# One column operation per slot, between two links of the running sums, in the two SAGE layers of a graph network kernel

## Chip, core and metric

The kernel runs on one core of one Trainium2 chip. The metric is the device time of one execution in microseconds (us); lower is better. A column operation here is a VectorE (DVE) instruction over one tile of 128 partitions by 128 elements; a wide operation covers seven such tiles (128 by 896).

## Reference, cut to what matters

A graph of 50,000 nodes with 50,000 edges sorted by destination goes through three SAGE layers and then two attention layers. The change touches the phases that the kernel calls layers 1 and 2 (the reference's weights `W1` and `W2`). Each needs, for every node, the sum of its neighbours' rows plus its own row:

```
def sage_gcn(h, W, b):
    agg = jax.ops.segment_sum(h[edge_src], edge_dst, num_segments=N)
    agg = (agg + h) * inv[:, None]
    return agg @ W + b
h = sage_gcn(feats, W0, b0)
h = jax.nn.relu(_layernorm(h, g0, be0))
h = sage_gcn(h, W1, b1)
h = jax.nn.relu(_layernorm(h, g1, be1))
```

All of it is float32. The first matrix product is made ahead of the first sum, so that the kernel sums rows of 128 (in layer 1: 132, with the node's own table index and time beside them), adds the own row, normalises, applies the next weights.

## The kernel before

Edges lie in sorted order: partition p holds 392 consecutive slots (one edge or padding each). They are worked off in NU = 56 units of J = 7 slots. `sage_phase(layer, ...)` is run for layer 1 (`embed` true) and later for layer 2. Each is one block in which the engines run their own instruction lists, tied by semaphores:

- GpSimd (POOL) issues, for each unit, seven indirect DMAs (L927), one per slot, each of which gathers 128 rows into the ring `R` of RING = 8 units. Every fourth unit it also issues a capture (L912), an indirect DMA that writes four units of running sums out. The capture at unit 4m+3 waits for the semaphore `xe` of unit 4m, that is, for the rows `X` of that unit.
- SyncE (SP) loads the own rows `L` (3 units ahead, freed by `xe`), in layer 1 the edge messages, in layer 2 the residual `V`, and stores the results.
- VectorE (DVE) runs `sums(u)`: it waits for the unit's rows, then makes seven dependent column operations (L1010), each adding the running sum of the slot before to the slot's row where the destination is the same (`cont` is 0 or 1 per slot). Behind them two wide operations make the seven rows `X = R * lastf + L` (L1014, a multiplication by a 0-or-1 flag per slot, and L1016, the addition). The completion of L1016 raises `xe`. In the same turn of its loop the DVE then makes the variance of the unit before (L1040, L1059, L1043), scales the rows of the one before that (L1048), and in layer 1 the angles of the edge times (L1022 to L1026, three of them with two inputs in SBUF), in layer 2 the residual addition (L1033).
- ScalarE (ACT) squares `X` (L1078) as soon as `xe` is up, takes a square root (`deviation`, L1084), in layer 1 a sine (`encode`, L1118), and moves the results of TensorE out of PSUM. Square root and sine lie in different tables: the trace has an `ACT_TABLE_LOAD` ahead of each.
- TensorE (PE) transposes and multiplies; in layer 1 its PSUM banks are single, so that it waits for ScalarE.

The weighted phase of the first attention layer (`weighted_phase`, `mid` true) has, in its function `rows`, the same running sums (L1921) with a column operation per slot between them (L1951). It runs no gathers. That of the second (L1842 is its scatter on POOL, L1921, L1931 and L1933 its sums and rows) has the wide form.

Of the kernel before, what the change touches and what calls it, by code (L numbers as in the profile page):

```python
# [10 lines left out]
ALU = mybir.AluOpType  # L11
# [3 lines left out]
P = 128  # L15
J = 7
# [10 lines left out]
RING = 8  # L27
# [36 lines left out]
def fresh_semaphores(nc, st, names):  # L64
    assert len(names) <= len(st.pool), len(names)
    nc.gpsimd.sem_clear(range(st.pool[0].num, st.pool[-1].num + 1))
    nc.all_engine_barrier()
    return dict(zip(names, st.pool))
# [793 lines left out]
def sage_phase(nc, st, layer, table, self_e, out_t):  # L862
# [3 lines left out]
    embed = layer == 1  # L866
    width = W0COLS if embed else P
    slots = 1 if embed else 2
    LB, OB, NB, AHEAD, EB, VB = 4, 4, 4, 3, 4, 4
# [3 lines left out]
    s = fresh_semaphores(nc, st, names)  # L873
# [9 lines left out]
    with ExitStack() as ctx:  # L883
        sb = lambda n, sh, d=F32: ctx.enter_context(nc.sbuf_tensor(f"{n}_{st.phase}", sh, d))
        R = sb("R", [P, RING, J, width])
        L = sb("L", [P, LB, UW])
        X = sb("X", [P, NB, UW])
# [13 lines left out]
        wide = lambda ap: ap.rearrange("p (j d) -> p j d", d=P)  # L901
        per_row = lambda ap: ap.unsqueeze(2).broadcast_to([P, J, P])
# [88 lines left out]
        @block.vector  # L991
        def _(dve):
            own = Chain(dve, s["step"])

            def sums(u):
                dve.wait_ge(*landed(u))
                if embed:
                    own.mark(nc.vector.tensor_copy(st.gl_i[:, u * J:(u + 1) * J], R[:, u % RING, :, P + 1]))
                    own.mark(nc.vector.tensor_tensor(st.rel[:, u * J:(u + 1) * J], R[:, u % RING, :, P],
                                                     st.ew[:, u * J:(u + 1) * J], ALU.subtract))  # L1000
                dve.wait_ge(ld[u % LB], 16 * (u // LB + 1))
                if u >= NB:
                    dve.wait_ge(s["tp"], 2 * (u - NB) + 2)
                for j in range(J):
                    t = u * J + j
                    if t > 0:
                        before = R[:, u % RING, j - 1, 0:P] if j else R[:, (u - 1) % RING, J - 1, 0:P]
                        row = R[:, u % RING, j, 0:P]
                        own.wait()
                        own.mark(nc.vector.scalar_tensor_tensor(row, before, st.cont[:, t:t + 1], row,  # L1010
                                                                ALU.mult, ALU.add))
                own.wait()
                x = wide(X[:, u % NB, :])
                own.link(nc.vector.tensor_tensor(x, R[:, u % RING, :, 0:P], per_row(st.lastf[:, u * J:(u + 1) * J]),  # L1014
                                                 ALU.mult))
                nc.vector.tensor_tensor(x, x, wide(L[:, u % LB, :]), ALU.add).then_inc(s["xe"], 1)  # L1016

            def angles(u):
                a, r = ang[:, u % 2, :, :], st.rel[:, u * J:(u + 1) * J]
                if u >= 2:  # L1020
                    dve.wait_ge(s["tenc"], u - 1)
                own.link(nc.vector.tensor_tensor(a, r.unsqueeze(2).broadcast_to([P, J, TD]),  # L1022
                                                 st.wt[:, :].unsqueeze(1).broadcast_to([P, J, TD]), ALU.mult))
                own.link(nc.vector.tensor_tensor(a, a, st.bt[:, :].unsqueeze(1).broadcast_to([P, J, TD]), ALU.add))
                own.link(nc.vector.tensor_scalar(turn[:, :, :], a, MAGIC, None, ALU.add))
                nc.vector.scalar_tensor_tensor(a, turn[:, :, :], MAGIC, a, ALU.subtract, ALU.subtract  # L1026
                                               ).then_inc(s["ang"], 1)
                dve.wait_ge(s["ang"], u + 1)

            def with_x(u):  # L1030
                dve.wait_ge(s["o2"], 2 * u + 2)
                dve.wait_ge(x_in[u % VB], 16 * (u // VB + 1))
                nc.vector.tensor_tensor(O2[:, u % OB, :], O2[:, u % OB, :], V[:, u % VB, :], ALU.add  # L1033
                                        ).then_inc(s["tx"], 1)

            def variance(u):
                dve.wait_ge(s["sq"], u + 1)
                if u >= 2:
                    dve.wait_ge(s["sd"], u - 1)
                own.mark(nc.vector.tensor_reduce(ve[:, u % 2, :], wide(SQ[:, u % 2, :]), AX.X, ALU.add))  # L1040

            def variance_of_mean(u):
                nc.vector.scalar_tensor_tensor(ve[:, u % 2, :], ve[:, u % 2, :], 1.0 / P,  # L1043
                                               st.eps_e[:, u * J:(u + 1) * J], ALU.mult, ALU.add
                                               ).then_inc(s["ve"], 1)

            def normalise(u):
                nc.vector.tensor_tensor(wide(X[:, u % NB, :]), wide(X[:, u % NB, :]), per_row(rs[:, u % 2, :]),  # L1048
                                        ALU.mult).then_inc(s["nm"], 1)

            for k in range(NU + 6):
                if k < NU:
                    sums(k)
                if 1 <= k <= NU:
                    variance(k - 1)
                    own.wait()
                if 2 <= k < NU + 2:
                    dve.wait_ge(s["sd"], k - 1)
                    own.link(nc.vector.reciprocal(rs[:, k % 2, :], sd[:, k % 2, :]))  # L1059
                if 1 <= k <= NU:  # L1060
                    variance_of_mean(k - 1)
                if 2 <= k < NU + 2:
                    normalise(k - 2)
                    dve.wait_ge(s["nm"], k - 1)
                if embed and k < NU:
                    angles(k)
                if not embed and k >= 6:
                    with_x(k - 6)
            nc.vector.tensor_copy(st.tail[:, :], R[:, (NU - 1) % RING, J - 1, 0:P]).then_inc(s["tail"], 1)
            dve.wait_ge(s["tail"], 1)  # L1070

        @block.scalar
        def _(act):
# [6 lines left out]
            def deviation(u):  # L1080
                act.wait_ge(s["ve"], u + 1)
                if u >= 2:
                    act.wait_ge(s["nm"], u - 1)
                act.activation(sd[:, u % 2, :], ve[:, u % 2, :], ACT.Sqrt).then_inc(s["sd"], 1)  # L1084

            def features(u):
                for h, (lo, n) in enumerate(HALVES):
                    act.wait_ge(s["tp"], 2 * u + h + 1)
                    if u >= 2:
                        act.wait_ge(s["y"], 2 * (u - 2) + h + 1)  # L1090
                    act.activation(hT[:, u % 2, lo * P:(lo + n) * P], psA[:, 2 * (u % slots) + h, 0:n * P], ACT.Relu,
                                   scale=st.gb[:, affine:affine + 1], bias=st.gb[:, affine + 1:affine + 2]
                                   ).then_inc(s["ht"], 1)
# [20 lines left out]
            def encode(u):  # L1114
                act.wait_ge(s["ang"], u + 1)
                if u >= EB:
                    act.wait_ge(s["etp"], 2 * (u - EB) + 2)
                act.activation(EA[:, u % EB, :, 0:TD], ang[:, u % 2, :, :], ACT.Sin, scale=-TWO_PI  # L1118
                               ).then_inc(s["tenc"], 1)

            def edge_features(u):
                for h, (lo, n) in enumerate(HALVES):
                    act.wait_ge(s["etp"], 2 * u + h + 1)
                    if u >= 1:
                        act.wait_ge(s["ey"], 4 * (u - 1) + 4)
                    act.activation(eaT[:, lo * P:(lo + n) * P], psA[:, 2 + h, 0:n * P], ACT.Copy
                                   ).then_inc(s["ea"], 1)
# [11 lines left out]
            for k in range(NU + 5):  # L1139
                if 4 <= k < NU + 4:  # L1140
                    features(k - 4)
                    if embed:
                        edge_features(k - 4)
                if k >= 5:
                    products_out(k - 5)
                    if not embed:
                        scaled_products_out(k - 5)
                if embed and 4 <= k < NU + 4:
                    edge_products_out(k - 4, (0, 1))
                if k < NU:  # L1150
                    squares(k)
                if 1 <= k <= NU:
                    deviation(k - 1)
                    if embed:
                        encode(k - 1)
                if embed and 4 <= k < NU + 4:
                    edge_products_out(k - 4, (2, 3))

# [1170 lines left out]
```

## Time and profile before

| | |
|---|---|
| median of 3 runs | 4759.38 us (4758.93 to 4766.97) |
| the profiled execution | 4758.77 us, span 4757.0 us |
| PE, DVE, ACT, POOL busy | 66%, 75%, 39%, 61% of the span |
| layer 1, 809 to 1392 us | DVE busy 536.84 of 583 us |
| layer 2, 1439 to 1985 us | DVE busy 442.58 of 546 us |

The profile's busy shares are averages over sixteen phases; the two that the change touches hold about a quarter of the span. In what follows times in the trace are counted from the start of the span. A row names the source line, engine, operation and tiles, out<-in. "Idle before" is the time for which the engine did nothing ahead of the instruction, and what ended it; "issue" says that nothing in the profile ended it.

### The profile page before, as it was taken

Reading aid. Unit: us, or ns where it says so; the run is one execution under the profiler, and the core shown is the slowest. Engines: PE = TensorE matmul, PEld = TensorE weight load, DVE = VectorE, ACT = ScalarE, POOL = GpSimd, SP = SyncE. Lnnn points to the kernel's source line nnn. Section 1 sums busy time; section 2 is a strip of 40 time slices with the busy share of each in tenths; the row PEclk is TensorE's granted clock in tenths of the full one; section 3 lists DMA queues with packets and bytes.
Section 4 is the critical chain, followed back from the end, with each engine's and each line's share of the span. In section 5 each row is a group of like instructions: output and inputs, shape, how many; then the busy total and the mean of one; then the engine's idle time right before and its main releaser. Section 6 shows DMA issues by size and latency. Waiting matters only on the chain. (4 is left out here: it accounts for less than half of the span.)

```text
span 4757.0 us, 50740 instructions
## 1 busy us (share of the span) xinstructions
PE 3149.1 (66%) x13592; PEld 2114.4 (44%) x13592; DVE 3589.0 (75%) x7067; ACT 1878.5 (39%) x5113; POOL 2921.4 (61%) x2869
## 2 busy tenths in 40 slices
PE   7157775777773666548777688864777788376552
PEld 2035554566652444424444344443554444254441
DVE  9768886999966888767777366678975767787763
ACT  8147775889873555534444111102431111011110
POOL 0067775766637777577777477750007777177776
PEclk9579998899995555667777677777987877665655
DMA  5057776777755777667777476655976766265552
GB/s 161 24 179 248 257 254 196 224 246 255 248 194 165 235 240 237 217 205 268 260 267 258 158 206 204 196 155 215 374 290 188 208 203 203 84 229 186 185 181 71
DMA packets 542994, 995.91 MB, mean 209 GB/s; under 512 B 148463, under 2 KB 302903, under 8 KB 541902
## 3 DMA queue, kind: packets, MB, share of 16 engines
q1 hardware_dynamic: 443734, 805.40, 51.1%
q0 software_dynamic: 98976, 187.28, 13.7%
q8 instruction: 110, 1.80, 0.2%
q14 instruction: 174, 1.43, 0.1%
HBM read 544.99 MB, written 585.83 MB: 238 GB/s over the span
## 5 line engine op out<-in xcount | busy, mean ns | idle before, releaser
L1782 PE MATMUL psB<-w,hsT 128*128 128x256 f32 x1568 | 564.9, 486 | 0.0
L1842 POOL DMA_INDIRECT out<-C,node_i x392 | 421.7, 1076 | 224.0 <-issue 117.3
L1717 DVE TENSOR_TENSOR KV<-psB,E 128x512 f32<-128x512 f32 x448 | 277.7, 621 | 322.3 <-PE psB L1782 321.8
L1364 POOL DMA_INDIRECT R<-t,gl_i x392 | 434.5, 1108 | 123.0 <-issue 116.7
L679 POOL DMA_INDIRECT R<-in_x,xidx_i x392 | 397.7, 1014 | 148.0 <-issue 119.3
L927 POOL DMA_INDIRECT R<-t,src_i x392 | 387.2, 988 | 148.2 <-issue 115.2
L1757 ACT ACTIVATE hsT<-psA 128x512 f32<-128x512 f32 x224 | 114.9, 542 | 918.1 <-PE psA L1768 916.1
L927 POOL DMA_INDIRECT R<-t,gl_i x392 | 399.9, 1020 | 122.8 <-issue 117.1
L1651 POOL DMA_INDIRECT H<-hx,gl_i x392 | 384.1, 980 | 119.6 <-issue 118.4
L1651 POOL DMA_INDIRECT H<-c,gl_i x392 | 383.7, 979 | 119.5 <-issue 119.5
L1167 PE MATMUL psA<-ident,X 128*128 128x128 f32 x784 | 165.4, 374 | 406.3 <-DVE X L1048 277.9
L1782 PEld LDWEIGHTS psB<-w,hsT 128*128 128x128 f32 x1568 | 319.8, 230 | 146.7 <-issue 82.0
L1010 DVE SCALAR_TENSOR_TENSOR R<-R,cont 128x128 f32<-128x128 f32 x782 | 276.5, 354 | 120.9 <-DMA R<-t,gl_i 85.2
L1975 ACT ACTIVATE hT<-psA 128x512 f32<-128x512 f32 x224 | 114.7, 542 | 592.9 <-PE psA L2004 590.8
L2017 PE MATMUL psB<-w,hT 128*128 128x128 f32 x1568 | 327.3, 368 | 0.0
L1167 PEld LDWEIGHTS psA<-ident,X 128*128 128x128 f32 x784 | 125.7, 192 | 435.7 <-DVE X L1048 292.5
L1180 PE MATMUL psB<-w,hT 128*128 128x128 f32 x1568 | 312.5, 356 | 0.1
L1526 PE MATMUL psB<-w,hT 128*128 128x256 f32 x784 | 311.2, 528 | 0.0
L2017 PEld LDWEIGHTS psB<-w,hT 128*128 128x128 f32 x1568 | 273.6, 261 | 63.7 <-issue 53.0
L1768 PE MATMUL psA<-ident,H 128*128 128x128 f32 x784 | 147.7, 346 | 223.6 <-DMA H<-hx,gl_i 113.1
L1180 PEld LDWEIGHTS psB<-w,hT 128*128 128x128 f32 x1568 | 261.1, 250 | 63.0 <-issue 62.6
L1921 DVE SCALAR_TENSOR_TENSOR R<-R,cont 128x128 f32<-128x128 f32 x782 | 275.5, 352 | 17.9
(402 smaller groups left out, 7625.9 us busy)
## 6 DMA issues: line engine op xcount, KB each, us to landing
t<-O SPq DMA_DIRECT2D x112, 448.0 KB
edge_emb<-E SPq DMA_DIRECT2D x112, 448.0 KB, 4.7
E<-edge_emb SPq DMA_DIRECT2D x112, 448.0 KB, 5.2
vj<-KV SPq DMA_DIRECT2D x112, 448.0 KB, 6.0
V<-vj SPq DMA_DIRECT2D x112, 448.0 KB, 6.5
t<-O SPq DMA_DIRECT2D x56, 462.0 KB
xe<-R SPq DMA_DIRECT2D x56, 448.0 KB
t0e<-O SPq DMA_DIRECT2D x56, 448.0 KB, 3.5
```

The lines of the kernel that those rows point to most:

```text
L679: nc.gpsimd.indirect_dma_start(R[:, u % ring, j, :], None, x[:, :], bass.IndirectOffsetOnAxis(st.xidx_i[:, t:t + 1], 0)).then_inc(rows_in[ ...
L927: nc.gpsimd.indirect_dma_start(R[:, u % RING, j, :], None, table[:, :], bass.IndirectOffsetOnAxis(index[:, t:t + 1], 0)).then_inc(rows_in[ ...
L1010: own.mark(nc.vector.scalar_tensor_tensor(row, before, st.cont[:, t:t + 1], row, ALU.mult, ALU.add))
L1167: ins = nc.tensor.transpose(psA[:, 2 * (u % slots) + h, j * P:(j + 1) * P], X[:, u % NB, (lo + j) * P:(lo + j + 1) * P], st.ident[:, :])
L1180: ins = nc.tensor.matmul(bank[:, j * P:(j + 1) * P], hT[:, u % 2, (lo + j) * P:(lo + j + 1) * P], st.w[layer][:, :], start=False, stop=(j ...
L1364: nc.gpsimd.indirect_dma_start(R[:, u % RING, j, :], None, st.t2[:, :], bass.IndirectOffsetOnAxis(st.gl_i[:, t:t + 1], 0)).then_inc(rows_i ...
L1526: ins = nc.tensor.matmul(bank[:, j * 2 * P:(j + 1) * 2 * P], hT[:, u % 2, (lo + j) * P:(lo + j + 1) * P], st.w4[:, 0, 2 * P:4 * P], start= ...
L1651: nc.gpsimd.indirect_dma_start(H[:, v % KB, j, :], None, table[:, :], bass.IndirectOffsetOnAxis(st.gl_i[:, t:t + 1], 0)).then_inc(rows_in[ ...
L1717: nc.vector.tensor_tensor(KV[:, v % VB, lo:lo + n, :, :], psB[:, b, 0:n * 2 * P].rearrange("p (j c d) -> p j c d", c=2, d=P), E[:, v % QB, ...
L1782: ins = nc.tensor.matmul(bank[:, j * 2 * P:(j + 1) * 2 * P], hsT[:, v % 2, (lo + j) * P:(lo + j + 1) * P], st.w4[:, conv, 0:2 * P], start= ...
L1842: nc.gpsimd.indirect_dma_start(out[:, :], bass.IndirectOffsetOnAxis(st.node_i[:, t:t + 1], 0), C[:, u % OB, j * P:(j + 1) * P], None, boun ...
L2017: ins = nc.tensor.matmul(bank[:, j * P:(j + 1) * P], hT[:, u % 2, (lo + j) * P:(lo + j + 1) * P], weights, start=False, stop=(j == n - 1))
```

## The change

In `sums(u)`, the two wide operations L1014 and L1016 are taken out. In their place there are seven column operations `X_j = R_j * lastf_j + L_j`, one for each slot, the one of slot j standing behind the link of slot j+1. Each turn waits only for the link before it, so the column operation is not waited for by the next link. The last one raises `xe`. The form is that of `rows` in the weighted phase.

There is a second edit in layer 1: ScalarE now takes square root, then sine, in odd turns and sine, then square root, in even turns.

```diff
-                for j in range(J):
-                    t = u * J + j
-                    if t > 0:
-                        before = R[:, u % RING, j - 1, 0:P] if j else R[:, (u - 1) % RING, J - 1, 0:P]
-                        row = R[:, u % RING, j, 0:P]
-                        own.wait()
-                        own.mark(nc.vector.scalar_tensor_tensor(row, before, st.cont[:, t:t + 1], row,
-                                                                ALU.mult, ALU.add))
-                own.wait()
-                x = wide(X[:, u % NB, :])
-                own.link(nc.vector.tensor_tensor(x, R[:, u % RING, :, 0:P], per_row(st.lastf[:, u * J:(u + 1) * J]),
-                                                 ALU.mult))
-                nc.vector.tensor_tensor(x, x, wide(L[:, u % LB, :]), ALU.add).then_inc(s["xe"], 1)
+                summed = own.n
+                for j in range(J + 1):
+                    done = summed
+                    dve.wait_ge(s["step"], done)
+                    if j < J:
+                        scan(u, j)
+                        summed = own.n
+                    if j > 0:
+                        t = u * J + j - 1
+                        ins = nc.vector.scalar_tensor_tensor(X[:, u % NB, (j - 1) * P:j * P], R[:, u % RING, j - 1, 0:P],
+                                                             st.lastf[:, t:t + 1], L[:, u % LB, (j - 1) * P:j * P],
+                                                             ALU.mult, ALU.add)
+                        if j < J:
+                            own.mark(ins)
+                        else:
+                            ins.then_inc(s["xe"], 1)
+
+            def scan(u, j):
+                t = u * J + j
+                if t > 0:
+                    before = R[:, u % RING, j - 1, 0:P] if j else R[:, (u - 1) % RING, J - 1, 0:P]
+                    row = R[:, u % RING, j, 0:P]
+                    own.mark(nc.vector.scalar_tensor_tensor(row, before, st.cont[:, t:t + 1], row, ALU.mult, ALU.add))
...
-                    deviation(k - 1)
-                    if embed:
+                    if not embed:
+                        deviation(k - 1)
+                    elif k % 2:
+                        deviation(k - 1)
                         encode(k - 1)
+                    else:
+                        encode(k - 1)
+                        deviation(k - 1)
```

## Rows read from the trace of the kernel before

**Rows 1.** DVE timeline, layer 1, one turn: start us, us, instruction, merged count.
```profile
999.18 1.08 DVE L1040 TENSOR_REDUCE ve<-SQ 128x7 f32<-128x896 f32 x1
...
1004.59 2.68 DVE L1010 SCALAR_TENSOR_TENSOR R<-R,cont 128x128 f32<-128x128 f32 x7
1007.30 1.09 DVE L1014 TENSOR_TENSOR X<-R,lastf 128x896 f32<-128x896 f32 x1
1008.43 1.09 DVE L1016 TENSOR_TENSOR X<-X,L 128x896 f32<-128x896 f32 x1
1009.44 1.08 DVE L1040 TENSOR_REDUCE ve<-SQ 128x7 f32<-128x896 f32 x1
```

**Rows 2.** POOL timeline, layer 1: the pause ahead of a capture.
```profile
1343.98 1.04 POOL L927 DMA_INDIRECT R<-t,src_i  x1 [0.30 <-issue]
1348.88 1.01 POOL L912 DMA_INDIRECT cap<-R,cap_i  x1 [3.86 <-issue]
```

**Rows 3.** Groups by line, layer 1 (820 to 1390 us) and then layer 2 (1450 to 1980 us).
```profile
L927 POOL DMA_INDIRECT R<-t,src_i x376 | 371.6, 988 | 114.6 <-issue 110.6 <-DVE X L1016 2.4 <-DMA cap<-R,cap_i 1.5
...
L1118 ACT ACT_TABLE_LOAD x56 | 71.8, 1283 | 1.0
L1084 ACT ACT_TABLE_LOAD x55 | 70.6, 1283 | 1.0
...
L927 POOL DMA_INDIRECT R<-t,gl_i x384 | 392.4, 1022 | 117.1 <-issue 115.0 <-DVE X L1016 1.5 <-DMA cap<-R,cap_i 0.6
L1010 DVE SCALAR_TENSOR_TENSOR R<-R,cont 128x128 f32<-128x128 f32 x384 | 136.0, 354 | 96.5 <-DMA R<-t,gl_i 80.8 <-issue 3.1 <-PE psA L1167 0.7
```

**Rows 4.** Groups by line, layer 1: the other DVE operations with two inputs, and the sine.
```profile
L1048 DVE TENSOR_TENSOR X<-X,rs 128x896 f32<-128x896 f32 x55 | 59.4, 1080 | 0.0
...
L1022 DVE TENSOR_TENSOR ang<-rel,wt 128x448 f32<-128x448 f32 x55 | 36.3, 660 | 1.9
L1026 DVE SCALAR_TENSOR_TENSOR ang<-turn,ang 128x448 f32<-128x448 f32 x55 | 34.4, 626 | 1.9
L1024 DVE TENSOR_TENSOR ang<-ang,bt 128x448 f32<-128x448 f32 x55 | 34.4, 625 | 1.9
...
L1118 ACT ACTIVATE EA<-ang 128x448 f32<-128x448 f32 x55 | 31.7, 577 | 0.6
```

**Rows 5.** ACT timeline, layer 1: from one `hT` group to the next.
```profile
1015.03 1.35 ACT L1091 ACTIVATE hT<-psA,gb 128x512 f32<-128x512 f32 x2
...
1020.78 1.28 ACT L1084 ACT_TABLE_LOAD   x1
1022.07 0.21 ACT L1084 ACTIVATE sd<-ve 128x7 f32<-128x7 f32 x1
1022.30 1.28 ACT L1118 ACT_TABLE_LOAD   x1
...
1024.82 1.34 ACT L1091 ACTIVATE hT<-psA,gb 128x512 f32<-128x512 f32 x2
...
1035.06 1.34 ACT L1091 ACTIVATE hT<-psA,gb 128x512 f32<-128x512 f32 x2
...
1045.77 1.35 ACT L1091 ACTIVATE hT<-psA,gb 128x512 f32<-128x512 f32 x2
```

**Rows 6.** DVE timeline, weighted phase of the first attention layer, one turn.
```profile
3506.26 1.09 DVE L1902 TENSOR_TENSOR R<-V,alpha 128x896 f32<-128x896 f32 x1
3507.39 0.74 DVE L1921 SCALAR_TENSOR_TENSOR R<-R,cont 128x128 f32<-128x128 f32 x2
3508.05 0.34 DVE L1951 SCALAR_TENSOR_TENSOR C<-R,lastf,L 128x128 f32<-128x128 f32 x1
3508.31 0.35 DVE L1921 SCALAR_TENSOR_TENSOR R<-R,cont 128x128 f32<-128x128 f32 x1
3508.57 0.35 DVE L1951 SCALAR_TENSOR_TENSOR C<-R,lastf,L 128x128 f32<-128x128 f32 x1
...
3510.67 0.61 DVE L1951 SCALAR_TENSOR_TENSOR C<-R,lastf,L 128x128 f32<-128x128 f32 x2
3511.19 1.09 DVE L1902 TENSOR_TENSOR R<-V,alpha 128x896 f32<-128x896 f32 x1
```

**Rows 7.** POOL and DVE together, layer 2: three long gathers and a short one.
```profile
1452.28 1.79 POOL L927 DMA_INDIRECT R<-t,gl_i  x1 [0.30 <-issue]
...
1654.05 1.09 DVE L1014 TENSOR_TENSOR X<-R,lastf 128x896 f32<-128x896 f32 x1
1654.44 1.51 POOL L927 DMA_INDIRECT R<-t,gl_i  x1 [0.30 <-issue]
...
1731.19 0.94 POOL L927 DMA_INDIRECT R<-t,gl_i  x1 [0.30 <-issue]
...
1732.35 1.09 DVE L1016 TENSOR_TENSOR X<-X,L 128x896 f32<-128x896 f32 x1
1732.44 1.82 POOL L927 DMA_INDIRECT R<-t,gl_i  x1 [0.30 <-issue]
```

**Rows 8.** POOL beside a chain of column operations, weighted phase of the second attention layer.
```profile
4276.32 2.68 DVE L1921 SCALAR_TENSOR_TENSOR R<-R,cont 128x128 f32<-128x128 f32 x7
4276.41 1.11 POOL L1842 DMA_INDIRECT out<-C,node_i  x1 [0.30 <-issue]
```

**Rows 9.** First and last gather and last chain, layer 1, then the same of layer 2.
```profile
799.27 0.94 POOL L927 DMA_INDIRECT R<-t,src_i  x1 [29.03 <-POOLq L67]
...
1358.25 0.94 POOL L927 DMA_INDIRECT R<-t,src_i  x1 [0.30 <-issue]
...
1373.69 2.67 DVE L1010 SCALAR_TENSOR_TENSOR R<-R,cont 128x128 f32<-128x128 f32 x7
...
1439.78 0.97 POOL L927 DMA_INDIRECT R<-t,gl_i  x1 [3.58 <-POOLq L67]
...
1447.29 0.94 POOL L927 DMA_INDIRECT R<-t,gl_i  x1 [0.31 <-issue]
...
1449.82 2.31 DVE L1010 SCALAR_TENSOR_TENSOR R<-R,cont 128x128 f32<-128x128 f32 x6 [17.72 <-DMA R<-t,gl_i]
...
1975.08 1.82 POOL L927 DMA_INDIRECT R<-t,gl_i  x1 [0.30 <-issue]
...
1980.47 2.67 DVE L1010 SCALAR_TENSOR_TENSOR R<-R,cont 128x128 f32<-128x128 f32 x7 [4.39 <-DMA R<-t,gl_i]
```

**Rows 10.** DMA totals, 870 to 1380 us.
```profile
DMA packets 86658, 125.41 MB, mean 246 GB/s; under 512 B 55950, under 2 KB 55950, under 8 KB 86616
```

## The prediction, made before the changed kernel was built or run

> **What bounds the kernel now.** I read the page first for the order of the phases, then the groups by line over each of the two phases, then the timelines of DVE, POOL and ACT in the middle and at the ends of each.
>
> In layer 1 the DVE never rests. One turn of its loop goes from 999.18 to 1009.44 us [rows 1], 10.26 us, with no idle time in it; 56 turns make some 574 us. POOL is ahead of it and is held back: once in four units it pauses 3.86 us ahead of the capture, until the DVE has raised `xe` [rows 2]. Of such pauses of 3.9 us there are ten between 870 and 1380 us. The last gather is issued at 1358.25 and the last chain of sums starts only at 1373.69 [rows 9]: POOL's lead is 15.4 us. So in layer 1 a shorter DVE turn shortens the phase, until POOL is the slower.
>
> In layer 2 it is the other way round. POOL issues its 392 gathers without a pause (idle 117.1 us over 384 gathers, 0.30 us each, all of it "issue"), while the DVE waits 80.8 us for gathered rows [rows 3]. From the first to the last gather are 535.3 us [rows 9], 1.369 us a gather, 9.58 us a unit. A shorter DVE turn by itself gains nothing there but at the last unit.
>
> **What POOL can do at best.** A gather of 0.94 us and 0.30 us of issue are 1.245 us; seven are 8.72 us; a capture, 1.01 + 0.30 us, falls on every fourth unit, 0.33 us. That is 9.05 us a unit. The mean gather is longer than 0.94 us: 0.988 in layer 1, 1.022 in layer 2 [rows 3], which adds 0.31 and 0.55 us a unit. Where this comes from decides the forecast. A gather that starts 0.39 us behind L1014 takes 1.51 us, one that starts 0.09 us behind L1016 takes 1.82, and one that starts as L1014 does takes 0.94 [rows 7]. The excess is in each case what is left of the wide operation, less 0.13 us (1655.14 - 1654.44 - 0.13 = 0.57; 1733.44 - 1732.44 - 0.13 = 0.87). So an issue needs something at its beginning which a DVE operation with two inputs in SBUF holds for nearly all its length (some 0.9 of 1.09 us, since starts from 0.96 to 0.05 us behind the operation's are hit). All 32 gathers of over 1.3 us between 1450 and 1980 us (first at 1452.28 [rows 7], last at 1975.08 [rows 9]) stand so: 24 beside L1014 or L1016, 8 beside L1033. The Trainium skill names the partner: by its GPSIMD Engine Reference (Key points) GpSimd shares its SBUF interfaces with VectorE and contends with instructions that have two SBUF inputs. By that rule column operations with two inputs hold it too, and the trace agrees: 1.11 us for an issue 0.09 us into a chain [rows 8].
>
> **The change part by part.**
>
> *DVE, each turn.* Removed: from the first link to the next phase of the turn, 1009.44 - 1004.59 = 4.85 us [rows 1]. Put in its place: the same chain as in the weighted phase, from 3507.39 to 3511.19, 3.80 us for 14 column operations, at 0.26 us from start to start where they alternate [rows 6] (7 links by 0.39 us are 2.7, two wide ones 2.1; alternating, the operation between fills the wait of the link). Each turn is 1.05 us shorter: 9.21 us in layer 1.
>
> *ACT, layer 1.* Each turn loads two tables, 1.28 us each [rows 3, 5]. With the order turned every second time, two square roots stand together and two sines, so one load remains: -1.28 us. This is worth nothing by itself, as ACT waits for `xe`. Without it ACT would have been next: between two groups of `hT` lie 9.79 us, sometimes 10.71 [rows 5]; less 1.28 these are 8.5 and 9.4 us, so it stays covered by a turn of 9.4 or more. The square root of an even turn comes one sine later (0.58 us [rows 4]); its reader is a whole DVE turn behind, so nothing waits.
>
> *POOL, layer 1.* The wide operations are gone from the contention, seven more column operations are in. What the remaining ones cost depends on where gathers fall. An upper bound takes them at random: L1048 holds 0.9 of each 1.25 us, a hit costs 0.45 on average: 0.33 us a unit. The three half-wide ones of the angles (0.63 to 0.66 us [rows 4], 0.45 held) cost 0.08 each, 0.24. In a 3.80 us chain three issues fall, half of them on an operation, at about 0.09: 0.1 us with rounding. Together 0.67. The lower bound is today's 0.31, in which the pauses still help and L1014 is paid. I take 0.45, a little under the middle, since one hit sets the next issues behind it in the gaps. POOL then needs 9.05 + 0.45 = 9.50 us a unit, more than the DVE's 9.21: POOL becomes the bound of layer 1. The range of its unit is 9.36 to 9.72.
>
> *Layer 1, sum.* First gather at 799.27 as now. Last gather: 799.27 + 56 x 9.50 - 1.25 = 1330.0. The lead is used up, so the last chain starts 2.5 to 5.4 us behind the last gather's start, as in layer 2 [rows 9]; I take 3.5: 1333.5 against 1373.7, -40.2 us. The last chain is 1.05 us shorter. What follows (rest of the turn, four turns of ACT and PE) is as now. Layer 1: -41 us. Of these 28 are POOL's and 12 its lead.
>
> *POOL, layer 2.* Gone: 24 long gathers beside L1014 and L1016, 39.8 - 24 x 0.94 = 17.2 us of excess. Against it, gathers that these had pushed into gaps now meet L1048 and L1033 at random (0.33 for one, about 0.1 for the other behind it) and the longer chain (0.1): 0.53 us a unit against 0.55 now. Both ends: -17 us if nothing is hit in their stead, +12 if each of the two wide ones is hit alone (0.76 a unit). I take 0, as 0.53 lies next to today's 0.55. The last chain is 1.05 us shorter: -1 us.
>
> *Sum.* -41 - 1 = -42 us from 4758.8 (the profiled execution, whose span is 1.8 us less and which lies 0.6 below the median): 4717 us.
>
> **The rivals.**
>
> *A: the DVE stays the bound of layer 1, and layer 2 loses its stalls.* Then layer 1 goes at 9.21 us: from unit 3 on, 53 turns by 1.05 are -56 us, layer 2 gives -17 - 1. Total -74: 4685. For it: the wide operations account for the longest gathers. Against: L1048 and L1033 are as wide.
>
> *B: another engine or the DMA holds layer 1 back.* ACT's slow turns of 9.4 us, or the transfers: between 870 and 1380 us they ran at 246 GB/s [rows 10], which 9.5 instead of 10.26 us a unit makes 266. With 9.9 us a unit the gain is 20 us in place of 41, and with +12 in layer 2 it is 10: 4738 to 4750.
>
> *C: the chain never lets go.* In the old chain the links stand 0.39 us apart, and POOL gets in between. In the new one an operation starts before the one before has ended (0.26 against 0.35 us) [rows 6]. If the hold then passes from one to the next without a gap, an issue that falls into the chain waits until its end, some 3.80 - 0.62 = 3.2 us in every unit. POOL would need 9.05 + 3.2 + 0.3 = 12.5 us: layer 1 +127 us (702 in place of 574), layer 2 +165 (702 in place of 537): about 5050, slower. Against it: an operation of 128 columns blocks starts over 0.17 us at most (the 1.11 of [rows 8] against 0.94), of a step of 0.26; that leaves 0.09 us open. It decides as soon as issues in the chain wait over 1.5 us. No row shows gathers beside such a chain, as the weighted phase has none.
>
> *D: the column operations don't overlap.* By the old spacing of the links, 14 by 0.387 us are 5.42, a turn 0.57 us longer than now: +32 us in layer 1, nothing in layer 2, where POOL has that room: 4791. The pair of forms in the weighted phase speaks against it, at 0.26 us [rows 6]. The Trainium skill's page VectorE: DVE Perf Modes (Rules for kernel authors) speaks for D: chained operations pay the pipeline flush whatever their waits, so their count should be kept down. By that rule the time would be D's; this trace does not agree, with 0.26 us from start to start for operations of 0.35.
>
> **How the numbers follow.** The likeliest case (POOL bound in layer 1 at 9.36 to 9.72, layer 2 within -10 to +12) has 0.62 and spans 4699 to 4741 by its own terms. A has 0.18, B 0.10, C 0.06, D 0.02, and 0.02 is for no change that counts. A measurement of this kernel tells 0.2%, 9.5 us, from nothing. Faster: the first, A, and nearly all of B, 0.89; the same: 0.03; slower: C and D, 0.08. The range runs from A's 4685, a little lower for a DVE turn that gains more at the ends, to the upper part of B: 4680 to 4745.
>
> **What the profile would show.** Right: L1010 and its partner alternate at 0.26 us, from the first to the end of the chain 3.80 us; 56 or 57 table loads in layer 1 in place of some 111; POOL in layer 1 without pauses ahead of the captures, and the DVE waiting there for rows; last gather near 1330 us; in layer 2 first to last gather near 535 us, with long gathers beside L1048 and L1033 and none of 1.8 us beside the chain. Wrong: gathers of 2 to 4 us inside the chain (C); pauses of POOL still there and no waits of the DVE (A); ACT or PE waited for in every turn (B).

## The result: 20 us faster, half of the forecast

The changed kernel takes 4739.1 us (median of 5 runs, 4734.77 to 4747.48) against 4759.4 before; the ratio is 0.9956, 95% interval 0.9942 to 0.9971, which is 14 to 28 us. The forecast was 4717. The direction was right and the time lies in the range, near the upper end (4741) of the likeliest case, but the gain is half of what was forecast. The profiled execution took 4747.48 us, the slowest of the five, so its total says less than its parts.

The parts are read from the first and last gather of each phase. These are the rows of the changed kernel that answer to those shown of before [rows 9].

```profile
792.74 0.94 POOL L927 DMA_INDIRECT R<-t,src_i  x1 [29.12 <-POOLq L67]
...
1334.78 1.27 POOL L927 DMA_INDIRECT R<-t,src_i  x1 [0.31 <-issue]
...
1340.48 0.74 DVE L1026 SCALAR_TENSOR_TENSOR R<-R,cont 128x128 f32<-128x128 f32 x2
...
1389.08 0.97 POOL L1256 DMA_INDIRECT head<-cap,head_i  x1 [42.80 <-SPq L1241]
...
1404.09 0.97 POOL L927 DMA_INDIRECT R<-t,gl_i  x1 [3.59 <-POOLq L67]
...
1964.18 0.94 POOL L927 DMA_INDIRECT R<-t,gl_i  x1 [0.30 <-issue]
```

The row at 1389.08 is the next phase's first indirect DMA. In the kernel before it is this one:

```profile
1424.59 0.97 POOL L1241 DMA_INDIRECT head<-cap,head_i  x1 [44.07 <-SPq L1226]
```

Layer 1: from first to last gather 542.0 us, where it was 559.0; the last chain starts 5.7 us behind the last gather in place of 15.4. From the first gather to the next phase's first indirect DMA the phase takes 596.3 us in place of 625.3, so it gained 29. Layer 2: 560.1 us where it was 535.3, so it lost 25 in this execution. (The phases ahead of layer 1, which the change does not touch, took 7 us less by themselves. That is the size of what one profile can't tell.)

The groups of POOL over the whole run, from the page of the changed kernel:

```profile
L927 POOL DMA_INDIRECT R<-t,gl_i x392 | 423.8, 1081 | 122.8 <-issue 117.7
L927 POOL DMA_INDIRECT R<-t,src_i x392 | 406.2, 1036 | 148.3 <-issue 117.7
```

A gather takes 1.036 us in layer 1 (0.988 before) and 1.081 in layer 2 (1.022) [rows 3]: per unit 0.65 and 0.97 us over the undisturbed 0.943, where the forecast had 0.45 and 0.53. In layer 1 the pauses ahead of the captures are gone, but for the last capture, and the DVE now waits for rows there too (layer 2 had no such pauses but ahead of its last capture):

```profile
L912 POOL DMA_INDIRECT cap<-R,cap_i x14 | 14.9, 1063 | 13.2 <-DVE X L1013 9.2 <-issue 4.0
...
L998 DVE CAST gl_i<-R 128x7 int32<-128x7 f32 x54 | 11.2, 206 | 34.8 <-DMA R<-t,src_i 34.0
```

These are groups of layer 1, 820 to 1355 us. The 4.0 us of "issue" ahead of 13 captures are 0.3 us each, where one alone was 3.86 [rows 2]; the 9.2 us stand ahead of the last capture, which comes behind the last gather.

The cause is visible where POOL's and the DVE's timelines are laid side by side. This is layer 2 of the changed kernel, DVE first, then POOL:

```profile
1607.58 0.74 DVE L1026 SCALAR_TENSOR_TENSOR R<-R,cont 128x128 f32<-128x128 f32 x2 [6.51 <-DMA R<-t,gl_i]
1608.23 0.35 DVE L1013 SCALAR_TENSOR_TENSOR X<-R,lastf,L 128x128 f32<-128x128 f32 x1
1608.50 0.35 DVE L1026 SCALAR_TENSOR_TENSOR R<-R,cont 128x128 f32<-128x128 f32 x1
...
1609.81 0.35 DVE L1013 SCALAR_TENSOR_TENSOR X<-R,lastf,L 128x128 f32<-128x128 f32 x1
...
1610.86 0.61 DVE L1013 SCALAR_TENSOR_TENSOR X<-R,lastf,L 128x128 f32<-128x128 f32 x2
1611.41 1.09 DVE L1050 TENSOR_REDUCE ve<-SQ 128x7 f32<-128x896 f32 x1
```

```profile
1607.37 0.94 POOL L927 DMA_INDIRECT R<-t,gl_i  x1 [0.30 <-issue]
1608.62 1.04 POOL L927 DMA_INDIRECT R<-t,gl_i  x1 [0.30 <-issue]
1609.97 2.32 POOL L927 DMA_INDIRECT R<-t,gl_i  x1 [0.30 <-issue]
1612.59 0.95 POOL L927 DMA_INDIRECT R<-t,gl_i  x1 [0.30 <-issue]
```

The gather at 1608.62 starts 1.04 us into the chain and waits 0.10 us. The one at 1609.97 starts 2.39 us into it, 0.16 us behind the start of the ninth operation (1609.81), and waits 1.38 us. The last of the fourteen ends at 1611.47; less the 0.13 us of the prediction's rule, that is 1611.34 - 1609.97 = 1.37. It waited to the end of the chain.

I sorted all gathers and captures that start inside a chain, in both layers, by the operation (1 to 14) during which they start, and counted those that wait over 0.2 us beyond 0.943 us:

```
                 starts in operation: count x mean wait, us                        all
before           none                                                               0
changed          8: 1x1.62  9: 12x1.38  10: 11x1.09  11: 16x0.85  12: 14x0.59  13: 24x0.34   78, 60.3 us
```

In the first seven operations nobody waits more than 0.17 us; from the ninth on a gather that has to wait waits for the end of the chain. (One of the 24 in the thirteenth is something else. It starts at the end of the first chain of layer 1 and waits 0.60 us for L1032, the wide operation behind that chain.) In the ninth and tenth, 32 issues still get through. 29 of them start 0.21 to 0.22 us behind an operation's start, in the open 0.09 us; the other three start 0.18 to 0.20 us into the ninth. So an open piece is there, but an issue that is already waiting does not get it, though it does so earlier in the chain.

### The profile page after: what moved, and what is told of

Same layout as the page of the kernel before. It is cut to its first block and busy times, and to the rows that moved or that the text cites. A ratio compares the mean times of both kernels' runs of the same rounds, so it can differ in the third digit from the quotient of the medians.

```text
span 4745.7 us, 51245 instructions
## 1 busy us (share of the span) xinstructions
PE 3154.6 (66%) x13592; PEld 2111.0 (44%) x13592; DVE 3495.6 (74%) x7627; ACT 1806.0 (38%) x5057; POOL 2961.5 (62%) x2869
## 5 line engine op out<-in xcount | busy, mean ns | idle before, releaser
L1379 POOL DMA_INDIRECT R<-t,gl_i x392 | 433.4, 1105 | 122.9 <-issue 117.0
L927 POOL DMA_INDIRECT R<-t,gl_i x392 | 423.8, 1081 | 122.8 <-issue 117.7
L927 POOL DMA_INDIRECT R<-t,src_i x392 | 406.2, 1036 | 148.3 <-issue 117.7
```

Source lines behind the costliest of these rows:

```text
L927: nc.gpsimd.indirect_dma_start(R[:, u % RING, j, :], None, table[:, :], bass.IndirectOffsetOnAxis(index[:, t:t + 1], 0)).then_inc(rows_in[ ...
L1379: nc.gpsimd.indirect_dma_start(R[:, u % RING, j, :], None, st.t2[:, :], bass.IndirectOffsetOnAxis(st.gl_i[:, t:t + 1], 0)).then_inc(rows_i ...
```

## The experiments

The runs of one kernel differ by about 0.3% (no_turn: 4754.5 to 4770.0 us), so each kernel was run 4 to 12 times. The changed kernel stands beside 5 runs of the kernel before, l1_only, l2_only, break_mid and no_turn beside 23 (median 4758.8 us), the others beside 17 (4761.5). The parts come from one profiled execution of each kernel. The two numbers per layer that all runs below are compared by, from their traces: in layer 1 from the first gather to the next phase's first indirect DMA, in layer 2 from the first to the last gather, each with the sum of what the gathers took over 0.943 us.

```
                layer 1, excess     layer 2, excess    ratio of times, 95% interval
before          625.3     17.5      535.3     30.3
changed         596.3     36.6      560.1     54.2     0.9956  0.9942 to 0.9971
l1_only         594.8     32.9      545.0     37.3     0.9932  0.9919 to 0.9944
l2_only         625.0     17.2      550.8     43.2     1.0008  0.9999 to 1.0018
no_turn         624.6     42.7      554.8     47.1     1.0008  0.9997 to 1.0018
turn_alone      626.2     17.1      541.2     36.2     1.0003  0.9991 to 1.0015
break_mid       597.0     37.0      530.2     23.1     0.9918  0.9904 to 0.9931
break_early     594.9     33.3      538.2     30.7     0.9934  0.9920 to 0.9949
serial          654.0     33.3      528.4     19.9     1.0038  1.0023 to 1.0052
break_split     596.4     35.0      520.0     15.0     0.9892  0.9877 to 0.9906
```

### Which layer gains: l1_only and l2_only

One layer keeps the new form, the other takes the old one back; the turned order of ScalarE goes with layer 1.

```diff
             def sums(u):
...
+                if not embed:
+                    for j in range(J):
...
+                    return
                 summed = own.n
```

(`if embed` in l2_only. The lines left out are the seven links and the two wide operations of before.)

> Layer 1 as changed (with the turned order of ScalarE), layer 2 as before. Theory (the chain of column operations keeps POOL's gathers waiting from about its ninth operation to its end, in both layers): layer 1 gives what it gave in the changed kernel, first to last gather near 542 us in place of 559 and 12 us of POOL's lead, -29 us; layer 2 is back at 535 us. Total near 4730 us, ratio 0.994. Rival (the 24 us that layer 2 lost in the changed kernel's profile belong to that one execution, not to the form): about the changed kernel's 4739 us.

> Layer 2 as changed, layer 1 and ScalarE's order as before. Theory (held port): first to last gather of layer 2 near 560 us in place of 535, total +24 us, near 4783 us, ratio 1.005. Rival (loss of one execution, or noise): 4755 to 4762 us.

Measured: l1_only 4730.1 us (ratio 0.9932), l2_only 4762.4 us (1.0008, interval -0.5 to +8.6 us). All of the gain is layer 1's, and layer 2 gives nothing or costs a little. My +24 for layer 2 alone was too much: it rested on one execution. Over three profiles each, the gathers of layer 2 took 535.3, 545.0 and 541.2 us in the old form (before, l1_only, turn_alone) and 560.1, 550.8 and 554.8 in the new one (changed, l2_only, no_turn). That is 15 us more in the mean; the timed loss of l2_only is smaller still, and its profile made up some 13 us in the phases behind layer 2, which are untouched. The changed kernel's median lies 9 us above l1_only's, which differs from it in layer 2 alone. The exact size stays open; that the new form is not faster there is shown.

### What the chain does to the gathers: break_mid, break_early and serial

break_mid puts one gap in the chain: the link of slot 4 waits for all operations before it.

```diff
-                    dve.wait_ge(s["step"], done)
+                    dve.wait_ge(s["step"], own.n if j == 4 else done)
```

break_early is the same with `j == 2`. serial lets every operation wait for the one before:

```diff
-                    done = summed
+                    done = own.n
...
                     if j > 0:
+                        own.wait()
```

> As changed, but the link of slot 4 waits for all operations before it, so that the chain has one gap of some 0.39 us after seven operations instead of an overlap. Theory that the hold needs a run of more than eight overlapped operations: no gather inside the chain takes over 1.2 us, the chain is 0.12 us longer, layer 1's gathers need some 525 to 530 us, layer 2's some 535 to 540, total 4710 to 4722 us. Rival 1 (the hold belongs to the last third of the chain, whatever stands before): gathers of 1.3 to 2.3 us stay, only those that reach the gap get shorter, 4730 to 4740 us. Rival 2 (wide operations L1058 and L1043 are the loss): no change from 4739 us.

> As the run with a gap in the middle of the chain, but the gap stands ahead of the link of slot 2, after three operations, so that eleven overlapped ones follow. Theory 1 (the hold comes with the eighth overlapped operation of a run, wherever the run begins): gathers wait to the end of the chain only when they start at the eleventh operation or later (counted from 1), so waits of 0.3 to 0.9 us stay and those of 1.1 and 1.4 us vanish. Theory 2 (it belongs to the place in the chain or to the tiles there): waits of 1.1 and 1.4 us from the ninth and tenth operation stay as in the changed kernel. Time 4720 to 4738 us by the first, 4735 to 4742 by the second.

> The seven column operations and seven links each wait for the one before, so nothing overlaps: 14 steps of about 0.39 us. Theory (an issue of POOL gets in wherever no two operations overlap): no gather in the chain over 1.2 us, layer 2's gathers need 530 to 540 us; layer 1's DVE turn is 10.8 us, 0.57 longer than before, so layer 1 loses some 30 us: total 4775 to 4795 us. Rival (the hold comes from the number of two-input operations in a row, overlapped or not): long gathers stay and layer 2 loses too, above 4800 us.

The three measured: break_mid 4718.2 us (0.9918), break_early 4730.0 (0.9934), serial 4779.0 (1.0038). The DVE in break_mid, one chain of layer 2 (its first five operations are left out) and the start of the next, and POOL beside the next chain:

```profile
1600.41 0.34 DVE L1026 SCALAR_TENSOR_TENSOR R<-R,cont 128x128 f32<-128x128 f32 x1
1600.67 0.34 DVE L1013 SCALAR_TENSOR_TENSOR X<-R,lastf,L 128x128 f32<-128x128 f32 x1
1601.04 0.35 DVE L1026 SCALAR_TENSOR_TENSOR R<-R,cont 128x128 f32<-128x128 f32 x1
1601.31 0.35 DVE L1013 SCALAR_TENSOR_TENSOR X<-R,lastf,L 128x128 f32<-128x128 f32 x1
...
1606.48 0.79 DVE L1026 SCALAR_TENSOR_TENSOR R<-R,cont 128x128 f32<-128x128 f32 x2
...
1610.47 1.07 DVE L1050 TENSOR_REDUCE ve<-SQ 128x7 f32<-128x896 f32 x1
```

```profile
1606.55 0.94 POOL L927 DMA_INDIRECT R<-t,gl_i  x1 [0.30 <-issue]
1607.80 1.06 POOL L927 DMA_INDIRECT R<-t,gl_i  x1 [0.31 <-issue]
1609.17 0.94 POOL L927 DMA_INDIRECT R<-t,gl_i  x1 [0.30 <-issue]
```

The gap is the step from 1600.67 to 1601.04, 0.37 us where the others are 0.26. A gather that starts 2.69 us into the chain (1609.17) takes 0.94 us; it starts 0.03 us behind an operation's start (1609.14), where nothing holds it. The count of waits over 0.2 us in the chain:

```
                 starts in operation: count x mean wait, us                        all
changed          8: 1x1.62  9: 12x1.38  10: 11x1.09  11: 16x0.85  12: 14x0.59  13: 24x0.34   78, 60.3 us
break_early      10: 1x0.85  11: 5x0.85  12: 6x0.59  13: 12x0.35                   24, 12.9 us
break_mid        13: 1x0.60                                                         1,  0.6 us
serial           none                                                               0
```

The 0.60 us of break_mid are again the wait for L1032 behind the first chain of layer 1 (one of break_early's twelve in the thirteenth is that, too), so one gap of 0.1 us takes away all the waits of this kind. But the gap also moves the operations behind it by 0.1 us against the gathers, and many of these then start in the open piece, where they would not wait in any case. So the count alone does not tell why they are gone. This one counts only the issues that start 0.05 to 0.20 us into an operation, which have to wait at least for its end. (The first chain of a layer has no first link and is counted from 2 here; the one wait from the tenth operation of break_early stands in such a chain.)

```
                 held over 0.2 us / all of these, by operation
                 8      9      10     11     12     13
changed          1/24   12/15  10/10  17/17  14/14  23/23
break_early      0/5    0/19   0/22   6/6    6/6    11/11
break_mid        0/3    0/11   0/17   none   none   0/2
```

One of the 41 of break_early, beside its chain, in layer 2:

```profile
1439.58 0.35 DVE L1026 SCALAR_TENSOR_TENSOR R<-R,cont 128x128 f32<-128x128 f32 x1
...
1440.90 0.35 DVE L1013 SCALAR_TENSOR_TENSOR X<-R,lastf,L 128x128 f32<-128x128 f32 x1
1441.05 1.01 POOL L927 DMA_INDIRECT R<-t,gl_i  x1 [0.30 <-issue]
1441.16 0.35 DVE L1026 SCALAR_TENSOR_TENSOR R<-R,cont 128x128 f32<-128x128 f32 x1
```

It starts 0.15 us into the ninth operation (1440.90) and waits 0.07 us. In the changed kernel the one that started at the same place in the chain (1609.97) waited 1.38 us. In break_mid, too, none of the 28 in the ninth and tenth is held. So it is the length of the unbroken run, and neither the place in the chain nor the tiles. In the changed kernel the first two links stand 0.39 us apart, the run begins with the second operation, and the ninth is its eighth; in break_early it begins with the fourth (1439.58), and the eleventh is its eighth. In l1_only a gather starts in the eighth operation of the first chain of layer 1, whose run begins at once. That operation is the eighth of its run, and the gather waits 1.91 us, to the end of the chain and of L1032 close behind it. Theory 1 of break_early holds; the one exception is the gather of the changed kernel that was held from the eighth operation, the seventh of its run (no_turn has one such, too). In break_mid neither run is longer than seven. Whether it is eight operations or the 1.85 us that seven of them take, and why, no run shows. serial, which has the same fourteen operations and no overlap, has no such wait, so the number of two-input operations is not the reason. It also shows what they would cost without overlap, the prediction's rival D: layer 1 takes 654.0 us, 28.7 more than before (forecast 32). All three totals lie where the theory had them. Of the parts, layer 2's gathers came out a little faster than expected (530.2 us in break_mid, 528.4 in serial), and layer 1 of break_mid missed.

For in layer 1 the gap returned nothing (542.3 us from first to last gather, 525 to 530 expected). The phase takes 597.0 us in break_mid and 596.3 in the changed kernel, and the gathers' excess stays at 37 us. By my count of what stood on the DVE when a gather began, 27.2 us of the changed kernel's 36.6 belong to the chain, 5.7 to L1058 (the scaling of `X`) and 3.3 to the angles; in break_mid 5.7 belong to the chain, 23.5 to L1058 and 7.6 to the angles. The difference of the two kernels, 21 us in the medians, lies in layer 2: 560.1 to 530.2 us in the profiles, of the slowest execution of the one and the fastest of the other.

### ScalarE's order: no_turn and turn_alone

```diff
-                    if not embed:
-                        deviation(k - 1)
-                    elif k % 2:
-                        deviation(k - 1)
+                    deviation(k - 1)
+                    if embed:
                         encode(k - 1)
-                    else:
-                        encode(k - 1)
-                        deviation(k - 1)
```

turn_alone is the kernel before with only the second part of the change.

> As changed, but ScalarE loads both tables in every turn of layer 1, as before. Theory (ScalarE's loop is next behind the DVE's, 9.6 us or more with both loads, up to 10.7 where TensorE is slow): layer 1 goes at 9.9 to 10.2 us a unit in place of 9.7, POOL pauses again ahead of its captures, 10 to 28 us more than the changed kernel: 4750 to 4767 us. Rival (the turned order is worth nothing): 4739 us.

> Only ScalarE's turned order in layer 1; the sums and the two wide operations as before. Theory (the DVE binds layer 1 at 10.26 us a turn, ScalarE's loop is covered): table loads halved, time within 5 us of 4759. Rival (ScalarE's loop already sets part of layer 1, so that the 25 us between the changed kernel and the one without the turned order are ScalarE's in any case): 4735 to 4745 us.

Measured: no_turn 4764.2 us (1.0008), turn_alone 4763.1 us (1.0003). The turned order alone is worth nothing, and the new form of the sums without it is worth nothing either; together they take 29 us out of layer 1. The groups of ScalarE in no_turn, 820 to 1380 us of layer 1, show who waits:

```profile
L1145 ACT ACTIVATE E<-psB 128x512 f32<-128x512 f32 x158 | 93.3, 591 | 57.5 <-PE psB L1214 55.0
L1094 ACT ACT_TABLE_LOAD x55 | 70.6, 1283 | 1.0
L1128 ACT ACT_TABLE_LOAD x54 | 69.3, 1283 | 1.0
L1088 ACT ACTIVATE SQ<-X 128x896 f32<-128x896 f32 x54 | 50.9, 942 | 13.7 <-DVE X L1013 13.7
```

ScalarE waits for `X` 13.7 us in all, and in the changed kernel 55.3 us:

```profile
L1088 ACT ACTIVATE SQ<-X 128x896 f32<-128x896 f32 x54 | 51.2, 948 | 55.3 <-DVE X L1013 55.2
L1094 ACT ACT_TABLE_LOAD x28 | 35.9, 1283 | 0.5
L1128 ACT ACT_TABLE_LOAD x27 | 34.6, 1283 | 0.5
```

So with both loads ScalarE, which also waits 55.0 us for TensorE's `psB`, is as slow as the DVE was. From its first to its last squaring of `X` in layer 1 are 563.2 us in no_turn, 10.24 us a turn, against 564.3 us in the kernel before and 537.7 in the changed one (9.78 a turn). Three rows name the other side, the DVE waiting for ScalarE in no_turn, 35.0 us in all:

```profile
L1050 DVE TENSOR_REDUCE ve<-SQ 128x7 f32<-128x896 f32 x55 | 59.4, 1080 | 13.9 <-ACT SQ L1088 13.5
L1032 DVE TENSOR_TENSOR ang<-rel,wt 128x448 f32<-128x448 f32 x54 | 33.8, 626 | 13.7 <-ACT EA L1128 13.0
L1069 DVE RECIPROCAL rs<-sd 128x7 f32<-128x7 f32 x55 | 11.1, 201 | 9.8 <-ACT sd L1094 8.5
```

My expectation had POOL pause again ahead of its captures in no_turn; it did not. The gathers were through after 549.8 us, and the other 20 us came behind them: the last squaring of `X` starts 27.4 us behind the last gather, in the changed kernel 9.6.

### The version that the runs point to: break_split

break_mid, and L1058 and L1043 (the wide operations left in both phases) in two halves each, of four and three slots, the second raising the semaphore:

```diff
-                nc.vector.tensor_tensor(O2[:, u % OB, :], O2[:, u % OB, :], V[:, u % VB, :], ALU.add
-                                        ).then_inc(s["tx"], 1)
+                for lo, n in HALVES:
+                    o = O2[:, u % OB, lo * P:(lo + n) * P]
+                    ins = nc.vector.tensor_tensor(o, o, V[:, u % VB, lo * P:(lo + n) * P], ALU.add)
+                ins.then_inc(s["tx"], 1)
...
+                for lo, n in HALVES:
+                    x = wide(X[:, u % NB, :])[:, lo:lo + n, :]
+                    ins = nc.vector.tensor_tensor(x, x, rs[:, u % 2, lo:lo + n].unsqueeze(2).broadcast_to([P, n, P]),
+                                                  ALU.mult)
+                ins.then_inc(s["nm"], 1)
```

> The gap in the middle of the chain, and in addition the two other wide operations that both phases make behind it (the scaling of X, L1058, and in layer 2 the residual, L1043) in two halves each, so that a gather waits for half a wide operation at most. Theory (POOL's excess over 0.94 us a gather is what binds both layers, and most of it now stands beside these two): no gather over 1.6 us in either layer, excess down from 37 to 20 us or less in layer 1 and from 23 to 12 in layer 2; the DVE turn is 0.1 to 0.2 us longer (9.45 us in layer 1), so layer 1 is then bound by both; total 4695 to 4710 us. Rival (the excess only moves to the next operation, as it did in layer 1 from the chain to L1058): 4715 to 4722 us.

Measured: 4712.3 us, ratio 0.9892 (0.9877 to 0.9906), 49 us under the median of before, the lowest median of all; its interval overlaps break_mid's. The time lies between the two ranges of the expectation. No gather takes over 1.6 us, as the theory had it. In layer 2 the excess fell to 15.0 us (12 expected) and the gathers were through after 520.0. In layer 1 the rival was right (35.0 us, 596.4), and now 19.1 us stand beside L1036, the last operation of the angles. The POOL groups of this kernel, layer 1 (820 to 1330 us) and layer 2 (1430 to 1930 us), say it in a line each:

```profile
L927 POOL DMA_INDIRECT R<-t,src_i x369 | 381.7, 1034 | 112.5 <-issue 109.7 <-DMA cap<-R,cap_i 1.8 <-DVE X L1013 0.9
...
L927 POOL DMA_INDIRECT R<-t,gl_i x375 | 368.5, 983 | 114.4 <-issue 111.9 <-DMA cap<-R,cap_i 1.8 <-DVE X L1013 0.6
```

In layer 1 four kernels with quite different DVE operations (changed, break_mid, break_early, break_split) all end at 595 to 597 us with 33 to 37 us of excess. POOL's idle time there is nearly all "issue", so the excess sets the phase. When one place is relieved, the gathers run into the next. One reading is that the DVE starts each turn when the rows have landed, so that its operations stand in a fixed relation to the gathers whatever they are; that is argued, not shown.

## Why the prediction came out at twice the gain

**The DVE's part was right.** The chain takes 1611.41 - 1607.58 = 3.83 us (forecast 3.80), at 0.26 us from start to start, in place of 4.85. Rival D falls: serial is the kernel in which every operation waits for the one before, and its median is 40 us above the changed one's. The rule that the prediction cites for D from the Trainium skill (VectorE: DVE Perf Modes, Rules for kernel authors), that chained operations pay the flush regardless, does not hold for this pair of operations.

**ScalarE's part was right.** There are 55 table loads between 820 and 1355 us, and the statement that its loop is next behind the DVE's is shown by no_turn (10.24 us a turn with both loads). The prediction called the turned order worth nothing by itself, which turn_alone confirms; it could have said what it is worth in this change: all of it, 25 us in the medians (4764.2 against 4739.1).

**POOL became the bound of layer 1, as forecast,** and its lead was given back nearly as forecast. The last gather is 54.3 us ahead of the next phase's first indirect DMA in place of 66.3, 12 us where the forecast had 13 with the shorter last chain. The last chain starts 5.7 us behind the last gather, not 3.5.

**The step that failed is the price of what holds POOL up,** the terms "0.45 us a unit" in layer 1 and "0.53" in layer 2. They measured 0.65 and 0.97. In both the term for the chain, "half of them on an operation, at about 0.09", in all 0.1 us a unit, was wrong in kind: from its eighth overlapped operation on, a run does not let a waiting issue in. By my count the chain costs 27.2 us over the 56 units of layer 1, 0.49 a unit, and 41.6 us in layer 2, 0.74.

In layer 1, with 9.70 us a unit in place of 9.50, the phase gained 29 us and not 41. The 0.65 lies close to the 0.67 of the upper bound that took the gathers at random, but that is chance: the bound had 0.33 for the scaling of `X` and 0.24 for the angles, where 0.10 and 0.06 were measured, and 0.1 for the chain. In break_mid, where the chain holds nobody to its end, the parts do come close to the bound's (0.42, 0.14 and 0.10), and the sum is the same 0.66. So the value under the middle, taken on the thought that one hit sets the next issues in the gaps, was too low even without the chain's hold. Why the sum stays where it is stays open.

In layer 2 a gain of 1 us was forecast, and by l1_only against the changed kernel the new form costs some 9. Of the missing 22 us, 12 are thus layer 1's and 10 layer 2's.

The chain's hold is rival C, which had 0.06, in a part of the chain: it set the deciding point at waits of over 1.5 us, and they reach 1.62, so gathers of 2.3 us and more stand beside the chain, where the forecast had none of 1.8. Its argument against itself, that 0.09 us stay open in every step, was true and not enough. break_mid, which takes this hold away, measured 4718.2 us, where 4717 was forecast for the change. That is luck and no proof of the forecast's parts: in its profile layer 1 gained 28 us and not 41, layer 2's gathers 5, and some 7 us came from phases ahead of layer 1 and 8 from behind layer 2 that nobody touched.

**Rival A fell** in both halves: layer 1 is POOL's, and the excess of layer 2 did not leave with L1014 and L1016. **Rival B fell as well,** though the 4739 us lie in its range of 4738 to 4750: in layer 1 the DVE waits for rows and hardly for ScalarE, and POOL, which issues the gathers, is not held back by transfers:

```profile
L927 POOL DMA_INDIRECT R<-t,src_i x371 | 385.4, 1039 | 113.1 <-issue 111.6 <-DMA cap<-R,cap_i 1.5
```

## What to carry to other kernels

Before an engine that is the bound is made faster, price the second and the third behind it from the trace; here ScalarE (10.24 us a turn with both loads) would have taken the whole gain, and POOL took half. Where POOL issues indirect DMAs beside the DVE, a long run of overlapped DVE operations with two SBUF inputs is worse for it than a few wide ones; a single wait in the middle of the run costs 0.1 us a unit and is worth 21 us here, all of it in layer 2. What a gather pays beside the DVE can't be taken off operation by operation: look at the phase's sum.

## What the runs showed that was not expected

A DVE operation with two SBUF inputs withholds something that an indirect DMA's issue on POOL needs at its start. A wide one does so for some 0.9 of its 1.09 us: in the kernel before, an issue 0.044 us behind the start of one was not held, one 0.051 us behind it was, for 0.91 us. A column operation does so for up to 0.17 us. Beside L1040, which has one input, 85 gathers took 0.944 us in the mean, the undisturbed time. After seven operations that overlap (0.26 us apart, 0.35 long), the eighth and later ones withhold it from a waiting issue until the run ends, up to 1.38 us later in the changed kernel, and 1.62 once. The Trainium skill's GPSIMD Engine Reference (Key points) has GpSimd share its SBUF interfaces with VectorE, with contention where a DVE instruction has two SBUF inputs; the trace agrees: all 32 gathers of over 1.3 us in layer 2 of the kernel before stand beside operations of that kind [rows 7].
